# Turning all tiles on TensorE, a narrower band buffer, other chunks and ranks in a windowed-attention and FFN kernel

**Trace summary.** How to read it: one execution, slowest core, us unless ns; L and a number is a source line. 1 busy time by engine, 2 the same in 40 slices (tenths; PEclk the granted TensorE clock), 3 DMA queues, 4 the chain that set the end, 5 groups by cost and what they waited for, 6 DMA issues and landing times.

```text
span 789.4 us, 12016 instructions; the slowest of 8 cores (773.1 to 789.4 us)
## 1 busy us (share of the span) xinstructions
PE 496.3 (63%) x3913; PEld 249.5 (32%) x3963; DVE 634.8 (80%) x794; ACT 631.5 (80%) x612; POOL 144.8 (18%) x125
## 2 busy tenths in 40 slices
PE   1445095166663467565557377767686678786986
PEld 1212042022220233221234134533353244443543
DVE  5585368988889898897899998999989998786461
ACT  2685579989799999999999999999989989520231
POOL 2131500121202002420000042033101301121122
PEclk9777597577876579796669687999799889998999
DMA  7757997085400102974302075644554625168011
GB/s 215 112 85 120 154 241 166 3 157 118 96 14 15 41 0 64 217 161 86 62 1 55 1 170 138 108 88 127 121 120 62 145 78 81 63 126 205 1 55 53
DMA packets 148816, 77.42 MB, mean 98 GB/s; under 512 B 131395, under 2 KB 132819, under 8 KB 148500
## 3 DMA queue, kind: packets, MB, share of 16 engines
q1 hardware_dynamic: 141364, 64.53, 36.5%
q0 software_dynamic: 5904, 10.75, 9.3%
q10 hardware_dynamic: 1488, 1.38, 0.7%
HBM read 44.26 MB, written 19.01 MB: 80 GB/s over the span
## 4 chain that ended last, share of the span: by engine, by line
DVE 29%; PE 20%; issue 15%; ACT 15%; DMA 13%; SPq 3%; POOL 2%; DVEq 1%; POOLq 0%; ACTq 0%
DVE s_ring L779 12%; ACT s_ring L991 7%; ACT s_ring L986 6%; PE ps_q L1217 4%; PE ps_q L1198 4%; DVE s_bst L716 3%; PE ps_q L1229 3%; DMA s_lnfm<-s_tokT 3%; SPq L674 3%; DMA Ebuf<-s_w 2%; DMA s_lnq<-s_tokT 2%; PE ps_q L1119 2%; DVE s_xk L868 2%; PE ps_q L1242 2%; PE ps_x L1150 2%
## 5 line engine op out<-in xcount | busy, mean ns | idle before, releaser
L779 DVE TENSOR_TENSOR s_ring<-s_D 128x2048 bf16<-128x2048 bf16 (+1 forms) x192 | 303.1, 1615 | 18.7 <-PE ps_x L1150 16.6
L991 ACT ACTIVATE s_ring<-s_ring,s_pcols 128x512 bf16<-128x512 bf16 (+1 forms) x378 | 290.8, 858 | 1.7 <-DVE s_ring L779 1.7
L986 ACT ACTIVATE s_ring<-s_ring,s_bdmgc 128x4096 bf16<-128x4096 bf16 x64 | 231.1, 3652 | 10.5 <-DVE s_ring L779 10.5
L1150 PE MATMUL ps_x<-s_ring,s_bd 128*32 128x256 bf16 (+1 forms) x1512 | 96.0, 365 | 153.6 <-ACT s_ring L991 49.6
L599 POOL TENSOR_TENSOR s_rs<-s_ve,s_mhalf 128x1 f32<-128x1 f32 (+2 forms) x34 | 41.7, 1226 | 439.4 <-DVE s_ve L721 439.4
L1150 PEld LDWEIGHTS ps_x<-s_ring,s_bd 128*32 128x32 bf16 x1512 | 34.6, 101 | 205.5 <-issue 203.7
L1217 PE MATMUL ps_q<-s_xk,s_wk 128*128 128x256 bf16 x512 | 69.5, 298 | 14.3 <-DVE s_xk L868 14.3
L1198 PE MATMUL ps_q<-s_wcp,s_stageS 128*128 128x512 bf16 x246 | 65.2, 413 | 8.0 <-DVE s_stageS L838 7.0
L587 POOL TENSOR_TENSOR s_x<-s_th,s_x 128x512 f32<-128x512 f32 x32 | 46.4, 1455 | 127.5 <-DVE s_th L886 127.5
L1229 PE MATMUL ps_q<-s_wr,s_xr 128*128 128x512 bf16 x242 | 63.6, 408 | 7.1 <-DVE s_y L878 5.9
L1242 PE MATMUL ps_q<-s_wv,s_kact 128*128 128x512 bf16 x244 | 62.5, 403 | 6.7 <-ACT s_th L1037 2.2
(11 more groups left out here) (113 smaller groups left out, 610.2 us busy)
## 6 DMA issues: line engine op xcount, KB each, us to landing
s_x<-xs SPq DMA_DIRECT2D x19, 512.0 KB, 5.2
out<-s_x SPq DMA_DIRECT2D x16, 512.0 KB, 3.3
s_xt<-xs SPq DMA_DIRECT2D x13, 512.0 KB, 4.6
VALbuf<-s_stageS SPq DMA_DIRECT2D x16, 256.0 KB, 4.2
s_v<-VALbuf SPq DMA_DIRECT2D x16, 256.0 KB, 4.2
Ebuf<-s_w SPq DMA_DIRECT2D x16, 256.0 KB, 4.6
s_wval<-W_val POOLq DMA_DIRECT2D x8, 256.0 KB, 10.7
s_wcp<-W_cproj POOLq DMA_DIRECT2D x8, 256.0 KB, 7.4
```

What stands on the lines that cost most here:

```text
L779: k = e.tensor_tensor(AP(s_ring[:, :].tensor, ring(G) + 8 * w * (v - rows(G)[0]), [[NR * 4096, 128], [2 * w, n], [w, 2], [1, w]]), AP(d, 2 ...
L986: e.activation(out=at, in_=at, func=AF.Gelu, bias=s_bdmgc[:, 0:1]).then_inc(a_act, 1)
L991: k = e.activation(out=at, in_=at, func=AF.Gelu, bias=s_pcols[:, j:j + 1])
L1150: i = e.matmul(ps_x[32 * cg:32 * cg + 32, w * ht:w * ht + w], s_bd32[:, pi * 128 + v * 32:pi * 128 + v * 32 + 32], act, start=(v == 0 and ...
```

**Timings so far.**

| | before |
|---|---|
| median of 3 runs | 791.45 us (790.3 to 793.68) |
| profiled execution, its own time | 790.98 us |
| its span, slowest core (other cores) | 789.4 us (773.1 to 784.7) |
| VectorE (DVE) busy | 634.8 us, 80% |
| ScalarE (ACT) busy | 631.5 us, 80% |
| TensorE (PE) busy | 496.3 us, 63% |
| 16 DMA engines, busy with the main hardware queue | 36.5% of the span |
| granted TensorE clock, mean of the core | 0.818 |

**Reference program.**

```python
x = x + attn(layernorm(x));  x = x + ffn(layernorm(x))     # C = 1024, 16 heads, window 64

def attn(x):
    disp = heads(x @ W_disp)           # 16 numbers per head
    val  = heads(x @ W_val)            # 64 numbers per head
    strain = windows(disp, 64) - disp[..., None, :]
    bond   = gelu(strain @ W_strain + rel_pos_emb @ W_pos) @ W_bond
    damage = sigmoid(gelu(strain @ W_dmg + b_dmg) @ W_dmg_out + b_dmg_out)
    w = softmax(where(causal, bond - 10 * damage, -inf))   # over the 64 places
    return einsum('bntd,bntde->bnte', w, windows(val, 64)) @ W_cproj

def ffn(x):
    x_prev = shift_by_one_token(x)
    r = sigmoid((mu_r * x + (1 - mu_r) * x_prev) @ W_r.T)
    k = (mu_k * x + (1 - mu_k) * x_prev) @ W_k.T
    return r * (relu(k) ** 2 @ W_v.T)
```

**Modification.** The chunks become 2, 4, 4, 4 and 2 tiles. All DMA transposes go: each normed tile is turned by eight TensorE transposes and evicted by VectorE or ScalarE, as the table `SIDE` says, and the band of weights is read back plainly into `s_e`, turned by TensorE (`btr`) and evicted (`bev`) half by half. A band row has 128 places for a head where it had 256; the values are loaded as two overlapping halves of 64 rows, and `app` has 32 matmuls of 64 columns. The evictions of `app` go from VectorE to ScalarE. A ring's subtraction is one instruction where chunks of two tiles had two. Six tiles of x are held for the second residual (`place`) instead of four. In chunks of two tiles the two kinds of logits have a PSUM bank each. The planner's ranks come from a table by name. Loads at the start are issued in another order and by other queues.

```diff
-TILES = (2, 4, 4, 2, 2, 2)
+TILES = (2, 4, 4, 4, 2)
-EB_P = NH * 256
+EB_P = NH * 128
-AHEAD = 2
+AHEAD = 1
-    k = 4 // TILES[c]
-    return range(k * q, k * q + k)
+    return range(q, 4, TILES[c])
-def by_dma(st):
-    return FIRST[1] <= st[1] if st[0] == "lns" else HALO < st[1] < FIRST[-1]
+SIDE = {"lnev": (-1, 13), "yev": (-1, 12), "bev": (0, 14), "valev": (-1, 10), "appev": (8, 2)}
+def side(name, t):
+    a, b = SIDE[name]
+    return "dve" if a <= t < b else "act"
+def place(t):
+    return {10: 6, 11: 7, 12: 0, 13: 1, 14: 2, 15: 3}.get(t, t % 4)
+URGENT = {name: u for u, names in {
+    2: "yev weight",
+    6: "val sexp ln2s",
+    8: "lnev smax cp",
+    10: "snorm app",
+    11: "valev",
+    12: "trl dsd dsdev str fin",
+    15: "ln2 rth",
+    18: "ln ssum mix k kv",
+    20: "lns btr bev ytr",
+    25: "dispev appev ffn",
+    30: "kev",
+    35: "r",
+    40: "disp x2",
+}.items() for name in names.split()}
+LAST = 5
+AFTER_STRAIN = "str smax ssum snorm app appev cp x2 ln2 ln2s ytr yev"
+FEED = "mix k kev r rth kv ffn fin"
+def urgency(key, rank):
...
+    last = name in AFTER_STRAIN.split() and key[1] >= FIRST[-1] or name in FEED.split() and 2 * key[1] >= FIRST[-1]
+    return URGENT[name] + LAST * last
...
-            if by_dma(("lns", t)):
-                add(("trd", t), "sp", 1.2, (("lns", t),), (), (("lns", t),))
-            else:
-                add(("trl", t), "pe", 1.0, (("lns", t), ("cident",)), ("Q",), (("lns", t),), 0.0, 10.0)
-                add(("lnev", t), "act", 1.03, (("trl", t),), (), (("trl", t),), 0.0, 10.0)
+            add(("trl", t), "pe", 1.0, (("lns", t), ("cident",)), ("Q",), (("lns", t),), 0.0, 10.0)
+            add(("lnev", t), side("lnev", t), took("lnev", t), (("trl", t),), (), (("trl", t),), 0.0, 10.0)
...
+                add(("btr", t, h), "pe", 1.0, (("read", t),), ("Q", f"band{h}"), ("e",) if h else (), 0.0, p)
+                add(("bev", t, h), side("bev", t), took("bev", t), (("btr", t, h),), ("wb",), (("btr", t, h),), 0.0, p)
...
-                add(("appev", t, h), "dve", 0.67, (("app", t, h),), (), (("app", t, h),), 0.0, p)
+                add(("appev", t, h), side("appev", t), took("appev", t), (("app", t, h),), (), (("app", t, h),), 0.0, p)
...
-                for v in rows(G):
-                    n = 3 if v == 3 and partner(G) else 4
-                    k = e.tensor_tensor(AP(s_ring[:, :].tensor, ring(G) + 8 * w * (v - rows(G)[0]), [[NR * 4096, 128], [2 * w, n], [w, 2], [1, w]]),
-                                        AP(d, 2 * pi * DW + 1 + offset(G, v, 0), [[row, 128], [4, n], [DW, 2], [1, w]]),
...
+                n = 16 // TILES[c] - partner(G)
+                e.tensor_tensor(AP(s_ring[:, :].tensor, ring(G), [[NR * 4096, 128], [2 * w, n], [w, 2], [1, w]]),
+                                AP(d, 2 * pi * DW + 1 + offset(G, 0), [[row, 128], [TILES[c], n], [DW, 2], [1, w]]),
...
-                e.dma_start(out=s_wb[:, :].rearrange("p (b n) -> p b n", n=128),
-                            in_=AP(d_eb.tensor, 63 + (t % 2) * EB_SLOT, [[EB_P - 1, 128], [1, EB_P]]),
-                            transpose=True).then_inc(l_read, 16)
+                e.dma_start(out=s_e[:, :], in_=AP(d_eb.tensor, 63 + (t % 2) * EB_SLOT,
+                                                  [[64 * (EB_P - 1) + 64, 2], [EB_P - 1, 64], [1, EB_P]])).then_inc(l_read, 16)
...
+            elif nm == "btr":
+                _, t, half = st
+                e.wait_ge(l_read, 16 * (t + 1))
+                b = empty(st)
+                for h in range(8):
+                    i = e.transpose(TB[b][:, 128 * h:128 * h + 128], s_e[:, 1024 * half + 128 * h:1024 * half + 128 * h + 128], s_ident[:, :])
```

More of the change, by code:

```diff
@@ L59, in partner, with took @@
     return g == 3 and q == TILES[c] - 1
-def by_dma(st):
-    return FIRST[1] <= st[1] if st[0] == "lns" else HALO < st[1] < FIRST[-1]
+SIDE = {"lnev": (-1, 13), "yev": (-1, 12), "bev": (0, 14), "valev": (-1, 10), "appev": (8, 2)}
+def side(name, t):
+    a, b = SIDE[name]
+    return "dve" if a <= t < b else "act"
+def took(name, t):
+    if name in ("valev", "appev"):
+        return 0.7 if side(name, t) == "dve" else 0.6
+    return 0.72 if side(name, t) == "dve" else 1.03
 def pair_at(t):
     return "lnq" if FIRST[1] + 2 <= t < FIRST[1] + 4 else "lnfm"
-LANDING = {"trd": 2.5, "yrd": 2.5, "ldx": 5.0, "vst": 4.0, "dump": 4.2, "read": 6.8, "ldv": 4.7, "ldx1": 3.0, "ldx2": 5.7, "out": 4.0}
+def place(t):
[15 more added lines that the diff above has]
+}.items() for name in names.split()}
+FRONT = 30
+LAST = 5
+AFTER_STRAIN = "str smax ssum snorm app appev cp x2 ln2 ln2s ytr yev"
+FEED = "mix k kev r rth kv ffn fin"
+def urgency(key, rank):
+    name = key[0]
+    if rank < 1:
+        return rank
+    if name[0] == "x" and name != "x2":
+        return FRONT
+    if name not in URGENT:
+        return rank
+    last = name in AFTER_STRAIN.split() and key[1] >= FIRST[-1] or name in FEED.split() and 2 * key[1] >= FIRST[-1]
+    return URGENT[name] + LAST * last
+LANDING = {"ldx": 5.0, "vst": 4.0, "dump": 4.2, "read": 4.0, "ldv": 5.5, "ldx1": 3.0, "ldx2": 5.7, "out": 4.0}
 def plan():
@@ L90, in add @@
         engine_of[key] = engine
-        urgent[key] = rank
-    add(("cident",), "act", 0.3, (), (), (), 8.0)
+        urgent[key] = urgency(key, rank)
+    add(("cident",), "act", 0.3, (), (), (), 6.5)
+    add(("cbdsd",), "act", 0.3, (), (), (), 10.0)
     for h in range(2):
-        add(("cwd", h), "act", 1.0, (), (), (), 10.5 + 2.5 * h)
-    add(("csmall",), "act", 0.7, (), (), (), 12.0)
+        add(("cwd", h), "act", 1.0, (), (), (), 12.0 + 2 * h)
+    add(("cbd32",), "act", 0.3, (("dsd0ev", 3),))
     add(("pos",), "pe", 1.0, (("cwd", 1),), ("Q", "Q"))
-    add(("own",), "act", 0.3, (("posev",),))
+    add(("own",), "act", 0.3, (("posev",), ("dsd0ev", 3)))
     add(("posev",), "dve", 0.7, (("pos",), ("lns", TILES[0] - 1)), (), (("pos",),))
@@ L104, in plan @@
         part = (1 - TILES[c] / 16) if partner(G) else 1.0
-        before = () if G else (("posev",), ("csmall",))
+        before = () if G else (("posev",), ("cbd32",))
         if G == BASE[c]:
@@ L110, in plan @@
         before = (("gelu", G),) if G else (("gelu", G), ("own",))
-        if q == 0 and not pi:
+        if q == 0 and (pi or TILES[c] == 2) and (c or g):
+            before += (("comb", c - 1, 3) if g == 0 else ("tanh", c, g - 1) if pi and TILES[c] == 2 else ("comb", c, g - 1),)
+        elif q == 0 and not pi and TILES[c] == 4:
             before += (("tanh", c, g),)
-        elif q == 0 and G:
-            before += (("comb", c, g - 1) if g else ("comb", c - 1, 3),)
         add(("lg", G), "pe", 0.8 if TILES[c] == 4 else 1.1, before, (), (f"ring{G % NR}",), 0.0, 0.0)
         if q == TILES[c] - 1 and pi:
-            before = (("lg", G),) + ((("snorm", FIRST[c - 1] - 1),) if c >= 2 else ())
+            before = (("lg", G),) + ((("snorm", FIRST[c - 1] - 1),) if c >= 2 else ()) + ((("gelu", G + 1),) if TILES[c] == 2 else ())
             add(("tanh", c, g), "act", 0.28 * TILES[c], before, (), (), 0.0, 0.0)
@@ L148, in plan @@
                 begun = (("sub", BASE[c - 1] - 1), ("xarg",)) if c > 1 else ()
-                add(("disp", c, hf), "pe", 2.0, tuple(("trd" if by_dma(("lns", u)) else "lnev", u) for u in (t - 1, t)) + begun,
+                add(("disp", c, hf), "pe", 2.0, tuple(("lnev", u) for u in (t - 1, t)) + begun,
                     ("Q",), (), 0.0, 10.0)
@@ L175, in plan @@
             add(("snorm", t), "dve" if c == NCH - 1 else "pool", 1.25 if c == NCH - 1 else 3.2, (("ssum", t),), ("w",), (), 0.0, p)
[L176 to L181, removed]
-            for h in range(2):
-                add(("app", t, h), "pe", 1.3, (("read", t), ("ldv", t), ("ldv", t + 1)), ("Q",) if h else ("Q", "S"),
-                    ("wb", f"v{t % 3}") if h else (), 0.0, p)
-                add(("appev", t, h), "dve", 0.67, (("app", t, h),), (), (("app", t, h),), 0.0, p)
+            add(("dump", t), "sp", 0.1, (("snorm", t),) + (("zero", 3),) * (t == 0), (f"eb{t % 2}",), ("w",))
+            add(("read", t), "sp", 0.2, (("dump", t),), ("e",), (f"eb{t % 2}",))
+            add(("ldv", t), "sp", 0.2, (("vst", t), ("vst", HALO)) + ((("ssum", t),) if t else (("sub", BASE[1] + 2),)) + ((("xapp",),) if t == 2 else ()),
+                (f"v{t % 2}",))
+            for h in range(2):
+                add(("btr", t, h), "pe", 1.0, (("read", t),), ("Q", f"band{h}"), ("e",) if h else (), 0.0, p)
+                add(("bev", t, h), side("bev", t), took("bev", t), (("btr", t, h),), ("wb",), (("btr", t, h),), 0.0, p)
+            add(("ldx2", t), "sp", 0.1, (("snorm", t),), (f"x2{place(t)}",), ())
+            for h in range(2):
+                add(("app", t, h), "pe", 1.3, (("bev", t, h), ("ldv", t)), ("Q",) if h else ("Q", "S"),
+                    ("wb", "band1", f"v{t % 2}") if h else ("wb", "band0"), 0.0, p)
```

(160 more changed lines are left out.)

71 lines of the change are left out of this document (32 added, 39 removed).

**After the run.** Slower: a run takes 5.4% more time than it did.

The kernel became slower: 833.93 us against 790.88 us, a ratio of 1.0544 (95% interval 1.0508 to 1.058).

What follows compares the result with a forecast made beforehand. The prediction took ScalarE's GELU rings to set the pace through the middle, with VectorE nearly as full and room on TensorE. Its terms, -21.5 + 8 - 3 - 6, about -23 us, gave 768 us, range 748 to 790 us.

Steps and rivals of the forecast that it cites:

- the one that priced the read: At the end, reading the last tiles' band plainly, plus a transpose and an eviction, should save about 3 us.
- The waits of ScalarE at the start: At the start, the tanh of chunk 0 waits 8.37 and 13.14 us for TensorE; all 21.5 us taken off.
- ScalarE's work ahead of its last ring: Before the last ring, ScalarE gains about 8 us: evictions about +20, fewer rings give back 12, plus late tile evictions.
- VectorE's work, taken as even: On VectorE, 54 added evictions of about 0.7 us against 32 leaving and the merged subtractions: about even.
- The end: For the last tiles, a plain band read saves about 3 us, draining old tiles by urgency perhaps 6 us more.
- The strongest way to the other side: Four-tile last chunk but one leaves some 25 us of matmuls for the end: 806 us; chance of slower 0.13.

**Why the prediction was wrong.**

The main cause of the slowdown, 833.9 us against 790.9, is the plain read of the band in an order of the engines that did not allow for it. The read took 13 to 16 us for a tile, and the order was planned on 4.0 us. TensorE stood in front of the band transposes for 114 us in all, over 15 waits, with ring matmuls behind them in its queue; VectorE and ScalarE then ran dry. Either cure alone turned the loss into a gain. With the read issued as two halves of 64 rows the kernel took 744.7 us, a ratio of 0.9365 to the kernel before, and TensorE's waiting fell to 14.3 us. With only the planner's durations set to 14.5 us for the read and 10.0 us for the store it took 777.2 us, a ratio of 0.976.

The step that failed is the one that priced the read: "a plain read plus a transpose and an eviction should save about 3 us". It started from the 9.62 us of the transposing read at the end and took it, without a row for it, that leaving the transpose out makes a read shorter. In the changed kernel the plain read at the end took 14.56 us. The diff showed the pattern, two blocks of 64 rows, and the durations that the planner was given; the prediction set neither against the other. While that read alone moved, the DMA share was 0.14, about 2 of 16 engines. In halves the share was 0.85 and a half landed in a median of 4.8 us. With the rows of the read starting at an even place in DRAM (the band is then not shifted, and the kernel computes something else) the reads in the chain took 13.2 to 15.2 us and the kernel 836.4 us, so the odd offset is not the reason. That the number of engines, and not the number of transfers, makes the halves short rests on these shares and on a load of x in the trace of the changed kernel, one transfer of the same 512 KB whose outermost dimension is 128, which landed in a median of 5.3 us; a single read of the band over more engines was not tried.

The second fault of that step is where it put the price: once, at the end. A late band costs all engines in the middle, and for that the sum had nothing. ScalarE's idle time between 120 us and the last GELU ring went from 24.4 to 82.7 us, which is more than the whole loss of 43 us; the part behind the last ring grew by 10.5 us.

The other terms, point by point:

- The waits of ScalarE at the start, 21.5 us taken off: right in size. ScalarE's idle time in the first 120 us fell by 24.6 us, and the displacement matmuls of a pair of tiles wait 1.0 us for an eviction where they had waited 20.3 us for DMA. The loads at the start were issued in another order as well, and what each edit gave was not tried apart. The weights did not load over the queue of the transposes, as the prediction had it: GpSimd issued most of them, 10.75 MB through the software queue, and SyncE issued the transposes. The sum does not hang on this.
- ScalarE's work ahead of its last ring, +8 us: right in size, wrong in place. Its whole work grew by 7 us, but ahead of the last ring it was 602.9 us where it had been 603.9; behind it, it was 35.6 us where it had been 27.6.
- VectorE's work, taken as even: right, 632.0 against 634.8 us; an eviction of a turned half band took 0.684 us where 0.7 was estimated.
- The end, 3 us less for the band and 6 us for the order of the old tiles: with the read in halves the part behind the last ring was 10.6 us shorter, and a read there took 6.08 us instead of 9.62. How much of this the order gave is not shown.
- The strongest way to the other side, the four-tile chunk that leaves 25 us of matmuls for the end: not what happened. With the read in halves the part behind the last ring was 102.4 us where it had been 113.0, with the same four-tile chunk.
- The size of the gain without the fault: too small. With the read in halves it was 52 us (744.7 against 797.0, the kernel before in the same series), not 23. In the profiles of the two the last ring ends 38.3 us earlier: ScalarE has 23.9 us of idle time less in the first 120 us, 11.4 us less between there and the last ring, and 3.0 us less work. The end is 10.6 us shorter. The prediction had no gain for the middle, because it took ScalarE there as full, and its 8 us of added work were to fall there.

**What to carry to other kernels.**

Where a fixed order is planned from durations, check each changed transfer's duration in a trace before trusting the order: a wait in an in-order queue holds all that stands behind it, and here 10 us too little for each read turned a gain into a loss of 43 us. Look at the outermost dimension of a DMA's pattern, and at the DMA share while only that transfer moves; here a share of 0.14, near 2/16, went with an outermost dimension of 2. And a plan with too long a duration is not safe either: with the read in halves but planned at 14.5 us, the kernel took 766.5 us instead of 744.7, and 26 us more stood behind the last ring.

**What the runs showed of the hardware.**

- A transfer of 512 KB on about two engines (DMA share 0.14) took 13 to 16 us and held what was issued behind it on its queue: the 16 stores of the band had a median of 12.1 us to landing, where four of them in the chain that had no read ahead of them took 3.8 to 5.1 us, and an issue of SyncE took 12.24 us.
- VectorE evicted 128x1024 bf16 from PSUM in 0.684 us, the same as 128x512 f32 (0.683 us). ScalarE took 1.02 us for the first and 0.59 us for the second.
- In 8 us in which TensorE did nothing the granted clock was 0.50, its lower level of 1.2 GHz. Over the span the mean granted clock was 0.81 with the long waits and TensorE busy for 64% of it, and 0.85 with the read in halves and TensorE busy for 71%.
